# Second pass: the four operands of the matmuls split in row layout and turned by DMAs

**Profile.** One profiled execution on the slowest core, in us unless ns is written; L12 is line 12 of the kernel. 1 busy time (PEld: TensorE's weight loads), 2 busy tenths in 40 slices (PEclk: granted clock), 3 DMA queues, 4 the chain that ended last, 5 costly groups with the idle time before them and its releaser, 6 DMA issues.

```text
span 3108.2 us, 55762 instructions
## 1 busy us (share of the span) xinstructions
PE 2935.3 (94%) x18982; PEld 1927.2 (62%) x18982; DVE 2381.0 (77%) x5480; ACT 1211.9 (39%) x2058; POOL 367.1 (12%) x516
## 2 busy tenths in 40 slices
PE   5888888789999999999999999999999999999997
PEld 4877777646565656565666565656565656565664
DVE  6676677667878787878787878787878787878786
ACT  1777767543333333333333333333333333333331
POOL 2133333100000000000000000000000000000000
PEclk9899999899999999999999999999999999999999
DMA  9964444401111111111111111111111111111100
GB/s 313 351 211 131 131 127 134 150 14 62 41 61 41 61 41 61 41 61 41 61 41 61 41 61 41 61 41 61 44 58 46 56 42 60 53 49 54 48 30 22
DMA packets 79380, 241.28 MB, mean 78 GB/s; under 512 B 21422, under 2 KB 21422, under 8 KB 79096
## 3 DMA queue, kind: packets, MB, share of 16 engines
q1 hardware_dynamic: 62792, 176.87, 15.9%
q10 hardware_dynamic: 10672, 41.94, 3.4%
q0 software_dynamic: 5760, 20.97, 3.3%
HBM read 146.38 MB, written 93.39 MB: 77 GB/s over the span
## 4 chain that ended last, share of the span: by engine, by line
PE 65%; DVE 17%; DMA 7%; issue 6%; ACT 4%; POOL 1%; DVEq 0%; ACTq 0%; POOLq 0%; SPq 0%
PE ps L920 12%; PE ps L918 12%; PE ps L921 12%; PE ps L899 6%; PE ps L927 4%; PE ps L928 4%; PE ps L929 4%; DMA agg_rows<-xn,e_idx 4%; DMA xn<-in_x_dram,e_dst 3%; DVE zreg L1282 2%; PE ps L842 2%; DVE zreg L1270 2%; PE ps L958 1%; DVE zreg L1279 1%; ACT phi L698 1%
## 5 line engine op out<-in xcount | busy, mean ns | idle before, releaser
L918 PE MATMUL ps<-w_hi,zreg 128*128 128x512 f16 x1264 | 479.8, 380 | 0.0
L920 PE MATMUL ps<-w_lo,zreg 128*128 128x512 f16 x1264 | 479.8, 380 | 0.0
L921 PE MATMUL ps<-w_hi,zreg 128*128 128x512 f16 x1264 | 479.7, 380 | 0.0
L918 PE MATMUL ps<-mreg,zreg 128*128 128x512 f16 x1264 | 479.1, 379 | 0.0
L920 PE MATMUL ps<-mreg,zreg 128*128 128x512 f16 x1264 | 479.1, 379 | 0.0
L921 PE MATMUL ps<-mreg,zreg 128*128 128x512 f16 x1264 | 479.1, 379 | 0.0
L674 ACT ACTIVATE zreg<-ps,sc 128x512 f16<-128x512 f32 x316 | 200.1, 684 | 422.6 <-PE ps L899 422.6
L1373 DVE SCALAR_TENSOR_TENSOR phi<-ps,sc,phi 128x512 f32<-128x512 f32 x158 | 118.6, 751 | 256.8 <-ACT phi L702 256.8
L698 ACT ACTIVATE phi<-ps,sc 128x512 f32<-128x512 f32 x158 | 107.2, 678 | 471.0 <-PE ps L929 471.0
L551 POOL TENSOR_TENSOR phi<-phi,z 128x1024 f32<-128x1024 f32 x79 | 150.3, 1902 | 1142.3 <-DVE z L1390 1142.3
L1270 DVE SCALAR_TENSOR_TENSOR zreg<-ps,sc,zreg 128x512 f16<-128x512 f32 x316 | 221.4, 742 | 8.9 <-ACT zreg L674 6.0
(11 more groups left out here) (263 smaller groups left out, 6182.7 us busy)
## 6 DMA issues: line engine op xcount, KB each, us to landing
xreg<-in_x_dram SPq DMA_DIRECT2D x156, 512.0 KB, 3.3
greg<-agg_rows SPq DMA_DIRECT2D x78, 512.0 KB, 4.1
out_dram<-zreg SPq DMA_DIRECT2D x78, 512.0 KB, 2.6
agg_rows<-zreg ACTq DMA_DIRECT2D x10, 2048.0 KB, 15.0
agg_rows<-zreg ACTq DMA_DIRECT2D x16, 1024.0 KB, 5.5
zreg<-in_L_gnn_W_dram SPq DMA_DIRECT2D x1, 4096.0 KB, 14.3
agg_rows<-zreg ACTq DMA_DIRECT2D x1, 4096.0 KB, 13.4
zreg<-in_L_mix_Wo_dram SPq DMA_DIRECT2D x2, 1536.0 KB, 7.8
```

The lines of the kernel that those rows point to most:

```text
L918: pe.matmul(bank(4 + h), hi[:, c, :], u_hi[:, c, cols], start=(quarter == 0 and c == 0), stop=False)
L920: pe.matmul(bank(4 + h), hi[:, c, :], u_lo[:, c, cols], start=False, stop=False)
L921: mm = pe.matmul(bank(4 + h), lo[:, c, :], u_hi[:, c, cols], start=False, stop=(quarter == 3 and c == C - 1))
```

**Starting point.**

| what | before |
|---|---|
| time | 3122.97 us |
| the profiled execution's own span | 3108.2 us |
| TensorE matmul busy, of the span | 2935.3 us, 94% |
| VectorE | 2381.0 us, 77% |
| ScalarE | 1211.9 us, 39% |
| GpSimd | 367.1 us, 12% |
| VectorE: one low half (128x512) of y or a, L1270 | 742 ns |
| VectorE: one bias step (128x512), L1282 | 1257 ns |
| mean DMA rate | 78 GB/s |
| load of one tile of x, from issue to landing | 3.3 us |

**Task.**

```python
xn = _layernorm(x, axis=-1)
x = x + _L0_gnn_ref(xn, edge_index, L0_gnn_W, L0_gnn_b) \
      + _L0_mix_ref(xn[None], L0_mix_Wq, L0_mix_Wk, L0_mix_Wv, L0_mix_Wo)[0]
x = x + _L0_ffn_ref(_layernorm(x, axis=-1)[None], L0_ffn_w_in, L0_ffn_w_out, L0_ffn_w1, L0_ffn_w2,
                    L0_ffn_wg, L0_ffn_we, L0_ffn_gb, L0_ffn_eb)[0]
# gnn: h = xn @ W.T + b; rows summed over 2500 edges and self loops with norms of the degrees
# mix: q, k, v per head (16 heads of 64); phi = elu + 1; ctx = phi_q @ (phi_k.T v) / (phi_q . k_sum + eps); ctx @ Wo
# ffn: shared SwiGLU (hidden 32) + top 2 of 8 experts, gated by group and expert probabilities
```

**Modification.** TensorE no longer turns the four operands. ScalarE writes the fp16 high half of each in row layout, VectorE (y, n) or GpSimd (x, a) writes the low half, and SyncE issues a transposing DMA for each half, 128 x 1024 fp16, in the order n, y, x, a: eight a tile, all on SyncE's queue, beside the two loads and the store of a tile. Each waits for its half and for its destination to be read. xT, nT, yT and aT have one buffer each. The fixed scales are moved into the statistics and z, and the bias times the row sum is made by ScalarE and added to the loaded x by GpSimd, instead of by VectorE after the mix. Both column halves of y's product now come before a's. The order of the work on each engine is new, x is prepared one step earlier, and the experts' small results move to banks 0 and 1. Longer runs of removed lines, which stand in the listing above, are cut.

```diff
-    P2_FIRST = 2
+    P2_FIRST = 4
...
+        xT = sb("xT", [P, 2, C, P], F16)
+        nT = sb("nT", [P, 2, C, P], F16)
...
+        parts = zreg[:, 0:6 * D].bitcast(F16)
+        yT, aT = [parts[:, 2 * k * D:2 * (k + 1) * D].rearrange("p (k c n) -> p k c n", k=2, c=C) for k in range(2)]
+        xs, ys, as_, ns = [parts[:, 2 * k * D:2 * (k + 1) * D].rearrange("p (k n) -> p k n", k=2)
+                           for k in range(2, 6)]
...
+        biased = wvbd[:, :, :].rearrange("p c n -> p (c n)")
...
-            for t in range(-1, P2_FIRST):
+            for t in range(-2, P2_FIRST):
...
+            def until(s, value):
+
+                if not isinstance(value, int):
+                    value = sp.to_reg(value)
+                sp.wait_ge(consts, NCONST)
+                wait(sp, s, value)
...
-                if (t + 2).within(NT):
-                    wait(sp, xp_ready, count_of(t - 1, 2, 2))
-                    wait(sp, y_turned, count_of(t - 1, 2, 2))
+                post, last, prep, ahead = [(t + d).within(NT) for d in (-1, -2, 1, 2)]
+                p, o, n, m = t - 1, t - 2, t + 1, t + 2
+                if ahead:
+                    until(mix_read, count_of(p, 2, 2))
+                    until(y_lo, count_of(p, 1, 1))
                     if t.base == 0:
                         sp.wait_ge(mid_pe, 5)
...
+                    load2(m)
+                if post:
+                    until(fin_done, count_of(o, 1, 1))
+                    until(n_hi, count_of(p, 1, 1))
+                    sp.dma_start_transpose(nT[:, 0, :, :], ns[:, 0, :]).then_inc(n_turned, 16)
+                    until(n_lo, count_of(p, 1, 1))
+                    sp.dma_start_transpose(nT[:, 1, :, :], ns[:, 1, :]).then_inc(n_turned_lo, 16)
+                if prep:
+                    until(y_mixed, count_of(t, 1, 1))
+                    until(y_hi, count_of(n, 1, 1))
+                    sp.dma_start_transpose(yT[:, 0, :, :], ys[:, 0, :]).then_inc(y_turned, 16)
+                    until(y_lo, count_of(n, 1, 1))
+                    sp.dma_start_transpose(yT[:, 1, :, :], ys[:, 1, :]).then_inc(y_turned_lo, 16)
+                if ahead:
+                    until(q_done, count_of(n, 2, 2))
+                    until(x_hi, count_of(m, 1, 1))
+                    sp.dma_start_transpose(xT[:, 0, :, :], xs[:, 0, :]).then_inc(x_turned, 16)
+                    until(x_lo, count_of(m, 1, 1))
+                    sp.dma_start_transpose(xT[:, 1, :, :], xs[:, 1, :]).then_inc(x_turned_lo, 16)
+                if last:
+                    until(out_ready, count_of(o, 2, 2))
+                    r, rows = rows_of(o)
+                    sp.dma_start(out[r, :], xp[o.slot][0:rows, :]).then_inc(stored[o.slot], 16)
+                if prep:
+                    until(mix_done, count_of(t, 2, 2))
+                    until(a_hi, count_of(n, 1, 1))
+                    sp.dma_start_transpose(aT[:, 0, :, :], as_[:, 0, :]).then_inc(a_turned, 16)
+                    until(a_lo, count_of(n, 1, 1))
+                    sp.dma_start_transpose(aT[:, 1, :, :], as_[:, 1, :]).then_inc(a_turned_lo, 16)
...
+                if m.within(NT):
+
+                    pool.wait_ge(x_hi, count_of(m, 1, 1))
+                    pool.tensor_tensor(xs[:, 1, :], xn[:, :], xs[:, 0, :], ALU.subtract).then_inc(x_lo, 1)
+                if n.within(NT):
                     pool.wait_ge(z_chain, count_of(n, 4, 4))
                     p3 = phi[:, :].rearrange("p (h d) -> p h d", d=DH)
                     pool.tensor_tensor(p3, p3, z16[:, :, None].to_broadcast([P, H, DH]), ALU.mult)\
                         .then_inc(a_ready, 1)
+                if m.within(NT):
+
+                    pool.wait_ge(bias_ready, count_of(m, 1, 1))
+                    pool.tensor_tensor(xin[m.slot], xin[m.slot], biased, ALU.add).then_inc(xb_ready, 1)
+                if n.within(NT):
+                    pool.wait_ge(a_hi, count_of(n, 1, 1))
+                    pool.wait_ge(a_ready, count_of(n, 1, 1))
+                    pool.tensor_tensor(as_[:, 1, :], phi[:, :], as_[:, 0, :], ALU.subtract).then_inc(a_lo, 1)
...
             def normalise(t):
                 act.wait_ge(x2_loaded[t.slot], t.turn * 16 + 16)
-                wait(act, x_turned, count_of(t - 1, 2, 2))
                 wait(act, y_ready, count_of(t - 1, 1, 1))
+                wait(act, x_lo, count_of(t - 1, 1, 1))
                 act.activation(xn[:, :], xin[t.slot][:, :], ACT.Identity, bias=mvt[:, bass.ds(t.n, 1), 0:1].rearrange("p a b -> p (a b)"),
                                scale=mvt[:, bass.ds(t.n, 1), 1:2].rearrange("p a b -> p (a b)"))\
                    .then_inc(xn_ready, 1)
...
+                act.wait_ge(xn_ready, count_of(t, 1, 1))
+                wait(act, x_turned, count_of(t - 1, 16, 16))
+                wait(act, x_turned_lo, count_of(t - 1, 16, 16))
+                act.activation(xs[:, 0, :], xn[:, :], ACT.Copy).then_inc(x_hi, 1)
+
+            def bias(t):
+
+                wait(act, xb_ready, count_of(t - 1, 1, 1))
+                act.activation(biased, bias_b[:, :], ACT.Copy, scale=rowsum[:, bass.ds(t.n, 1)])\
+                   .then_inc(bias_ready, 1)
+
+            def elu(t, h):
+
+                act.wait_ge(q_done, count_of(t, 2, h + 1))
+                if h == 0:
+                    wait(act, a_lo, count_of(t - 1, 1, 1))
+                e = phi[:, h * HALF:(h + 1) * HALF]
+                act.activation(e, bank(2 + h), ACT.Relu, scale=q_ninv).then_inc(q_chain, 1)
+                act.wait_ge(q_chain, count_of(t, 4, 2 * h + 1))
+                act.activation(e, e, ACT.Exp, scale=-1.0).then_inc(q_chain, 1)
+                act.wait_ge(q_chain, count_of(t, 4, 2 * h + 2))
+                act.activation(e, e, ACT.Copy, bias=-1.0).then_inc(qexp_done, 1)
 
             act.wait_ge(mid_pe, 3)
             act.wait_ge(mid_dve, MID_ALL)
-            act.wait_ge(mv_kept, NT)
-            normalise(Tile(0))
+            act.wait_ge(bias_loaded, 16)
 
             def step(t):
-                if (t - 2).within(NT):
-                    act.wait_ge(h_turned, count_of(t - 2, 1, 1))
+                post, last, prep, ahead = [(t + d).within(NT) for d in (-1, -2, 1, 2)]
+                p, o, n, m = t - 1, t - 2, t + 1, t + 2
+                if post:
+                    act.wait_ge(xn2_ready, count_of(p, 1, 1))
+                    wait(act, n_turned, count_of(o, 16, 16))
+                    wait(act, n_turned_lo, count_of(o, 16, 16))
+                    act.activation(ns[:, 0, :], xn2[:, :], ACT.Copy, scale=LN_SCALE).then_inc(n_hi, 1)
+                if prep:
+                    elu(n, 0)
+                    act.wait_ge(y_ready, count_of(n, 1, 1))
+                    wait(act, y_turned, count_of(t, 16, 16))
+                    wait(act, y_turned_lo, count_of(t, 16, 16))
+                    act.activation(ys[:, 0, :], gin[n.slot], ACT.Copy, scale=s_y).then_inc(y_hi, 1)
+                    elu(n, 1)
+                if last:
+                    act.wait_ge(h_turned, count_of(o, 1, 1))
                     wait(act, ffn_done, count_of(t - 3, 2, 2))
-                    act.activation(hwT_hi[:, :, :].rearrange("p c n -> p (c n)"), ps[:, 7, 0:2 * P], ACT.Copy)\
+                    act.activation(hwT_hi[:, :, :].rearrange("p c n -> p (c n)"), ps[:, 1, 0:2 * P], ACT.Copy)\
                        .then_inc(h_hi, 1)
...
+                    act.activation(sh3T[:, :], ps[0:3 * HID, 1, 2 * P:3 * P], ACT.Copy).then_inc(h_hi, 1)
+                if ahead:
+                    normalise(m)
+                    bias(m)
+                if prep:
+                    act.wait_ge(a_ready, count_of(n, 1, 1))
+                    wait(act, a_turned, count_of(t, 16, 16))
+                    wait(act, a_turned_lo, count_of(t, 16, 16))
+                    act.activation(as_[:, 0, :], phi[:, :], ACT.Copy).then_inc(a_hi, 1)
+                if post:
                     act.wait_ge(gate_chain, count_of(p, GATE_N, GATE_EXP))
                     act.activation(exb[:, :], exb[:, :], ACT.Exp).then_inc(gate_exp, 1)
...
-            def turn2(t, ready, what, turned, free, free_at):
-
-                pe.wait_ge(ready, count_of(t, 1, 1))
-                for h in range(2):
-                    if free is not None:
-                        wait(pe, free, free_at(h))
-                    for c in range(CH):
-                        mm = pe.transpose(wide(h, P, c), what[:, (h * CH + c) * P:(h * CH + c + 1) * P],
-                                          ident[:, :])
-                    mm.then_inc(turned, 1)
-
             def mix(t, part):
 
-                h, quarter = part // 4, part % 4
-                if quarter == 0:
+                side, h, first = part // 4, part // 2 % 2, part % 2 == 0
+                if part == 0:
+                    pe.wait_ge(y_turned, count_of(t, 16, 16))
+                    pe.wait_ge(y_turned_lo, count_of(t, 16, 16))
+                    if t.base == 0:
```

(155 more changed lines are left out.)

82 lines of the change are left out of this document (3 added, 79 removed).

**Outcome.** Run time went down by 3.4%.

The kernel takes 3016.48 us after the change (four runs, 3013.96 to 3017.97) against 3124.02 us before on the same chip: a ratio of 0.9655, 95% interval 0.9641 to 0.9668. It is 107.5 us faster, inside the range, but the forecast of 2870 us had the gain at 253 us.

What follows compares the result with a forecast made beforehand. TensorE was taken to bound the kernel: 3123 us less 275 us for the turns over 79 tiles gives 2848, plus about 22 for gaps, first tile and drain gives 2870 us, range 2835 to 3500.

Steps and rivals of the forecast that it cites:

- TensorE sets the pace before the change: In 1500 to 2000 us, TensorE's matmuls cover 497.4 of 500 us at granted clock 1.00, so it bounds the kernel.
- Removing the turns is worth 3.5 us a tile, 275 us in all: TensorE loses four groups of eight fp32 turns, 0.87 us each, all on the path that sets the end.
- The other engines have room, so they follow: VectorE falls under 20 us a tile, GpSimd rises to about 8; ScalarE and GpSimd stay well under 27.
- gaps, first tile and drain: Over the whole kernel, an allowance of about 22 us added to 2848 us.
- Slack by place in the step: Slack left for transfers looks long: yT half a tile's mix, aT half a tile, nT tightest with some 5 us.
- The transfers: Eight 256 KB transposing transfers a tile on one queue, priced by no row; at 2.6 us each they fill 20.8 us.
- the break-even: On the transfer queue, 3.8 us for each of a tile's eight transposing transfers.
- the way to slower: Turning takes twice the store's queue time, 5.2 us; eight fill 41.6 us a tile, about 3984 us; chance of slower 0.36.

**Why the prediction was right in direction and wrong in size.**

**The main cause.** The change gained 107.5 us because TensorE lost the 32 fp32 turns of a tile, and it fell 184 us short of what that is worth because the work it gave to GpSimd holds VectorE. Two GpSimd operations on 128x1024 elements, the bias add and the low half of a, run back to back while VectorE works on the expert gate. Small VectorE operations that need 0.2 us stand for up to 2.4 us until GpSimd's operation ends. VectorE works in program order, so the eviction that frees a bank for the next tile comes late, TensorE idles 1.9 us a tile, and after some of these pauses its clock falls to the lower level for a few microseconds. With the low half of a put first on GpSimd and the bias add made to wait until the gate is done, and every transfer and operation kept, the kernel took 2832.5 us, which is 184 us less than the changed kernel's 3016.5. (The kernel before took 3119.6 us beside the one and 3124.0 beside the other; by the ratios to it, 0.9078 and 0.9655, the gap is 180 us.) A tile took 27.2 us instead of 29.6, and 79 tiles of 2.3 us make that same 184 us.

**TensorE sets the pace before the change: right.** Its matmuls covered 497.4 of 500 us, with the clock at 1.00. Once nothing delays it, it is busy 500 of 500 us, with the turns gone.

**Removing the turns is worth 3.5 us a tile, 275 us in all: right, a little low.** The kernel with the bias add behind the gate is 287 us below the one before (3119.6 to 2832.5 on the same chip). Reading what a group costs by the start of the next matmul, 0.87 us for eight, held; the mean duration of one turn, 0.27 us, would have given more than twice as much. The tile before was also slightly longer than read: 31.0 us as a mean of five, 30.7 in the one that was measured. Of the 3.8 us between 31.0 and 27.2, some 0.16 are idle time that TensorE had before (2.6 us in 500), so the rest, 3.6 us, is close to the 3.5 us that the four groups of turns were priced at.

**The other engines have room, so they follow: this step failed.** It compared busy times with the length of a tile: VectorE under 20 us, GpSimd about 8, against 27. GpSimd came to 8.9, but the trace after has VectorE busy 417.95 of 500 us, 24.7 us of a 29.6 us tile, with the time in which its operations are held counted as busy. On top of the 2848 us that the turns alone would leave, 22 us were allowed for gaps, first tile and drain, and 168 came. That the time still fell inside the range of 2835 to 3500 us is luck: the range was that wide for the price of the transfers, which was not what cost the time.

What was left out is that the two engines are not independent. The gate's 128x8 operation on v had a median of 2.28 us after and 0.23 before, and the scaling of z (128x16) 1.51 us after and 0.17 before (then without the one further scalar that it has now). The operations named here end within 0.1 us of GpSimd's that held them: those of the gate with the bias add and the low half of a, the scaling of z with the low half of x. The Trainium skill, "SBUF — State Buffer", section "Who interferes with whom", says that a VectorE instruction with two SBUF inputs contends with a GpSimd instruction that reads SBUF, and that the loser fully blocks; the trace agrees for the operation on v, which reads two. The Trainium skill says in the same section that one with at most one SBUF input, outside the modes that use both port pairs, does not contend. The evictions that read PSUM and one SBUF operand agree, they kept their 0.75 us. But two TENSOR_SCALAR operations with one SBUF tensor were held as well, the scaling of z and the gate's 128x65 sum (1.57 us beside the low half of a, 0.20 without it); in which mode they ran no run here shows.

The hold stood in the trace before the change, too. VectorE's bias step (128x512) took 0.75 us when GpSimd was idle and 1.80 us when it started during GpSimd's product with z, which ran until 1526.19. The 1257 ns in the table of the kernel before is a mean over free and held ones, and so was the first sign of it:

```profile
1507.51 0.75 DVE L1282 SCALAR_TENSOR_TENSOR zreg<-wkb,rowsum,zreg 128x512 f32<-128x512 f32 x1
...
1524.29 1.90 POOL L551 TENSOR_TENSOR phi<-phi,z 128x1024 f32<-128x1024 f32 x1 [14.19 <-DVE z L1390]
...
1524.94 1.80 DVE L1282 SCALAR_TENSOR_TENSOR zreg<-wkb,rowsum,zreg 128x512 f32<-128x512 f32 x1
```

Nor was the room as wide as 20 against 27. In the run of 2832.5 us VectorE is busy 22.3 us a tile, 2.6 us of it in the two holds that are left, waits for ScalarE another 3.2, and waits for TensorE only 0.2: its chain from tile to tile is nearly as long as TensorE's.

**Slack by place in the step.** The prediction checked the slack of the transfers and never that of VectorE's own chain. In that chain the change had moved the first eviction of the mix from before the gate to behind it, and both column halves of a's product to the end of the step. That order alone is not the cause: with the eviction moved up between the parts of the gate the kernel took 3004.0 us, and TensorE waited instead at the experts' matmuls, for a low half that VectorE makes later in its step (hwT_lo). With the holds in it VectorE's step was as long as the tile wherever the eviction stood; with the holds mostly gone and the changed order kept, TensorE was never idle.

**The transfers: right that they fit, not how.** The open price was the eight transposing transfers. The sum took 2.6 us each, one after the other, with 3.8 us each as the break-even and 5.2 us as the way to slower. They land after 3.2 us, but each takes the issuing queue only 1.2 to 1.3 us, and they overlap, so eight fill some 10 us of it and not 20.8. With each low half's transfer cut to an eighth the kernel took 3013.6 us against 3016.5, so their bytes are not what costs time; and with all eight in place TensorE was busy 500 of 500 us in the run of 2832.5 us, so neither is their number.

**The clock.** TensorE stood idle for 2.26 us from 1508.3 and ran from 1511.8 to 1515.1 at a granted clock of 0.50, with twice the time between matmuls. Of 51 such pauses between 1000 and 2500 us 13 were followed by a fall like this, and the length of the pause alone does not tell which: the clock fell after the one of 2.30 us that ended at 1066.98, and stayed at 1.00 after the one of 2.28 us that ended at 1687.91. The clock's mean over the steady stretches was 0.98 to 0.99, 1 to 2% of 500 us, so some 0.3 to 0.6 us of each tile. With waits of at most 0.7 us for the eviction (a's low half first, then the bias add: 2887.5 us) it stayed at 1.00. So most of the 2.3 us is the wait itself and a smaller part the clock that follows from it.

**What to carry to other kernels.**

When work moves from VectorE to an idle GpSimd, ask not how busy each will be but which VectorE operations will want to start while GpSimd's long ones run, and whether they read two SBUF operands (here two TENSOR_SCALAR operations with one SBUF tensor were held too); put GpSimd's operations beside evictions from PSUM, by a wait if need be. A tiny operation with a mean far above its size is the sign of it in a profile, and a busy VectorE can be a held one. Once the bottleneck engine loses work, check the next engine's in-order chain from one tile to the next, not its busy sum.

**What was not expected of the hardware.**

- Swapping two GpSimd operations made the kernel 129 us faster, and a wait of 4.8 us a tile added to the second of them another 55 us, with no work removed by either.
- A held VectorE operation is shown as busy: 128x8 elements with 2.05 us, 0.23 us when free.
- Pauses of TensorE of nearly the same length (2.30 and 2.28 us) were followed by a lower clock once and not the other time.
- A transposing transfer of 128x1024 fp16 within SBUF lands in 3.2 us where a plain store of twice the bytes lands in 2.8, and eight of them a tile raise the DMA share from 0.13 to 0.52. The Trainium skill, "VectorE: DVE Perf Modes", section "The three transpose paths", lists 1309 ns for a 128x128 bf16 block turned by DMA; here eight fp16 blocks of that size in one transfer land in 3.2 us, well under eight times that figure.
- With one block instead of eight it still takes 2.7 us to land, so most of the 3.2 us is not proportional to its size.
